# Four attention layers, self-attention stage: query rows placed by DMA instead of masked on GpSimd, and one factor fewer on VectorE

### Which function is being tuned?

```python
def _fq(x, delta, zp, n_bits):
    xi = _round_ste(x / delta) + zp
    xq = jnp.clip(xi, 0.0, 2.0 ** n_bits - 1.0)
    return (xq - zp) * delta

sim = jnp.einsum('bhid,bhjd->bhij', _fq(q, dq, 128.0, 8), _fq(k, dk, 128.0, 8)) * SCALE
attn = jax.nn.softmax(sim, axis=-1)
out = jnp.einsum('bhij,bhjd->bhid', _fq(attn, dw, 0.0, 8), _fq(v, dv, 128.0, 8))
```

### What was edited?

The queries of a head are copied by a DMA of 16 partitions x 256 bytes from `QT1` into their place in `QM`, which a VectorE memset has zeroed once; SyncE issues 16 such copies ahead of the stage and then one behind each transpose, ten steps ahead. The mask on GpSimd goes. The product of reciprocal and 1/step goes from VectorE, and GpSimd's rounding multiplies with both, in the two operations that its instruction had before.

```diff
+            def own_rows(k):
+                t, h = k // H, k % H
+                rows_ = slice(h % HH * HD, (h % HH + 1) * HD)
+                if t:
+                    sp.wait_ge(signal("sa_sp"), k - H + 1)
+                sp.dma_start(QM[rows_, h, :], QT1[rows_, h // HH, t * P:(t + 1) * P]).then_inc(signal(f"sa_qm{h}"), 16)
+            sp.wait_ge(signal("sa_zero"), 2)
+            sp.wait_ge(signal("a_q"), 6 * NCH)
+            for h in range(H):
+                own_rows(h)
             for k in range(SAH):
                 sp.wait_ge(signal("sa_rn"), k + 1)
                 if k >= SAR:
                     sp.wait_ge(signal("sa_pv"), k - SAR + 1)
                 sp.dma_start(PT[k % SAR], RN[k % SAN], transpose=True).then_inc(landed(k)[0], 16)
+                if H <= k + ROWS_LEAD < SAH:
+                    own_rows(k + ROWS_LEAD)
...
-                g.tensor_tensor(QM[:, h:h + 2, :], QT1[:, half, t * P:(t + 1) * P].unsqueeze(1).broadcast_to((P, 2, P)),
-                                head_of16[:, h % HH:h % HH + 2].unsqueeze(2).broadcast_to((P, 2, P)), ALU.mult).then_inc(signal("sa_qm"), 1)
...
-                pool.wait_ge(signal("sa_fac"), k + 1)
+                pool.wait_ge(signal("sa_rec"), k + 1)
...
-                g.tensor_scalar(RB[k % SAN], EX[:, k % SAB, :], rfac[:, k % SAB:k % SAB + 1], 1.0, ALU.mult, ALU.mult).then_inc(signal("sa_rn"), 1)
+                g.tensor_scalar(RB[k % SAN], EX[:, k % SAB, :], rrec[:, k % SAB:k % SAB + 1], inv[:, 3:4], ALU.mult, ALU.mult).then_inc(signal("sa_rn"), 1)
...
-                if h % 2 == 0:
-                    pe.wait_ge(signal("sa_qm"), k // 2 + 1)
+                pe.wait_ge(signal(f"sa_qm{h}"), 16 * (t + 1))
...
             v.memset(e_all[:, 0:SAN * S // 2], 0.0).then_inc(signal("sa_zero"), 1)
+            v.memset(et_all[:, 0:S], 0.0).then_inc(signal("sa_zero"), 1)
...
-            def sa_factor(k):
-                dve.wait_ge(signal("sa_rec"), k + 1)
-                v.tensor_scalar(rfac[:, k % SAB:k % SAB + 1], rrec[:, k % SAB:k % SAB + 1], inv[:, 3:4], None, ALU.mult).then_inc(signal("sa_fac"), 1)
```

More of the change, by code:

```diff
@@ L40 @@
 SAN = 4
+ROWS_LEAD = 10
 SAS = 3
@@ L200, in program @@
         rrec = sb("rrec", [P, SAB])
-        rfac = sb("rfac", [P, SAB])
         SP = ps("SP", [P, NG, 512])
@@ L505, in _ @@
             powers(signal("mv0"), T, 2, mv[0][:, :, 1], 1.0, 1e-5, TB, T)
-            def sa_mask(t, pair):
-                h, half = 2 * pair, 2 * pair // HH
-                g.tensor_tensor(QM[:, h:h + 2, :], QT1[:, half, t * P:(t + 1) * P].unsqueeze(1).broadcast_to((P, 2, P)),
-                                head_of16[:, h % HH:h % HH + 2].unsqueeze(2).broadcast_to((P, 2, P)), ALU.mult).then_inc(signal("sa_qm"), 1)
             def sa_bias(t):
@@ L515, in sa_round @@
             def sa_round(k):
-                pool.wait_ge(signal("sa_fac"), k + 1)
+                pool.wait_ge(signal("sa_rec"), k + 1)
                 if k >= SAN:
                     pool.wait_ge(*landed(k - SAN))
-                g.tensor_scalar(RB[k % SAN], EX[:, k % SAB, :], rfac[:, k % SAB:k % SAB + 1], 1.0, ALU.mult, ALU.mult).then_inc(signal("sa_rn"), 1)
+                g.tensor_scalar(RB[k % SAN], EX[:, k % SAB, :], rrec[:, k % SAB:k % SAB + 1], inv[:, 3:4], ALU.mult, ALU.mult).then_inc(signal("sa_rn"), 1)
             pool.wait_ge(signal("a_q"), 6 * NCH)
             pool.wait_ge(signal("sa_zero"), 1)
-            for pair in range(H // 2):
-                sa_mask(0, pair)
             for k in range(SAH):
@@ L527, in _ @@
                 sa_round(k)
-                if h % 2 and t < T - 1:
-                    sa_mask(t + 1, h // 2)
                 if h == 4:
@@ L1462, in _ @@
                     sa_reciprocal(k - REC_LAG)
-                if 0 <= k - REC_LAG < SAH:
-                    sa_factor(k - REC_LAG)
                 for off, emit in ((6, sa_residual), (7, sa_statistics), (8, sa_aggregate)):
```

### Where does the old version spend its time?

How to read it: one execution, slowest core, us unless ns; L and a number is a source line. 1 busy time by engine, 2 the same in 40 slices (tenths; PEclk the granted TensorE clock), 3 DMA queues, 4 the chain that set the end, 5 groups by cost and what they waited for, 6 DMA issues and landing times.

```text
span 1276.2 us, 19550 instructions
## 1 busy us (share of the span) xinstructions
PE 1006.7 (79%) x6991; PEld 583.4 (46%) x6991; DVE 873.3 (68%) x1465; ACT 703.1 (55%) x1384; POOL 600.5 (47%) x566
## 2 busy tenths in 40 slices
PE   4888878888899998777777777777745665799998
PEld 3656655565566665222232223322223443465565
DVE  2777999999722134788889999899846898412211
ACT  2456666565422224788888888888843454211110
POOL 2254353544500000688898889898842555200000
PEclk7789999999999999666667666667566777899999
DMA  7710001010000010397887887878850000000000
GB/s 200 186 12 1 1 22 51 18 50 1 1 1 1 0 67 1 85 163 160 160 166 160 162 161 166 159 159 172 153 97 1 1 1 1 1 17 1 16 16 17
DMA packets 308299, 89.49 MB, mean 70 GB/s; under 512 B 292396, under 2 KB 306670, under 8 KB 307950
## 3 DMA queue, kind: packets, MB, share of 16 engines
q1 hardware_dynamic: 308205, 88.28, 32.8%
HBM read 16.31 MB, written 4.83 MB: 17 GB/s over the span
## 4 chain that ended last, share of the span: by engine, by line
PE 35%; DVE 21%; POOL 17%; issue 15%; DMA 6%; POOLq 3%; ACT 3%; SPq 1%; DVEq 0%; ACTq 0%
POOL E L519 11%; PE MP L765 9%; PE SP L885 9%; DVE nmx L1435 6%; PE SP L786 4%; DVE mx L1218 4%; DVE sm L1235 3%; POOLq L444 3%; PE SP L814 2%; DMA AT<-E 2%; POOL ET L509 2%; DVE X L1257 2%; PE MP L700 2%; DMA QTr<-E 1%; DVE X L1262 1%
## 5 line engine op out<-in xcount | busy, mean ns | idle before, releaser
L519 POOL TENSOR_SCALAR E<-hT,rfac 128x1024 uint8<-128x1024 f32 x256 | 287.3, 1124 | 52.8 <-DVE rfac L1443 46.5
L1435 DVE TENSOR_REDUCE nmx<-SP 128x1 f32<-128x1024 f32 x171 | 207.7, 1215 | 14.9 <-PE SP L836 14.2
L1095 ACT ACTIVATE hT<-SP,nms 128x1024 f32<-128x1024 f32 x171 | 190.6, 1115 | 5.6
L836 PE MATMUL SP<-kq,ET 128*128 128x512 bf16 x342 | 149.8, 534 | 16.7 <-ACT hT L1095 12.9
L1001 ACT ACTIVATE ET<-TP 128x512 f32<-128x512 f32 (+3 forms) x192 | 95.4, 525 | 98.1 <-PE TP L667 97.5
L442 POOL TENSOR_TENSOR E<-E,rec 128x1232 f32<-128x1232 f32 x32 | 72.7, 2273 | 118.5 <-DVE rec L1240 85.4
L1218 DVE TENSOR_REDUCE mx<-SP 128x16 f32<-128x1232 f32 x64 | 91.4, 1428 | 41.5 <-PE SP L648 32.3
L442 POOL TENSOR_TENSOR hT<-hT,rec 128x1232 f32<-128x1232 f32 x32 | 73.2, 2287 | 90.1 <-DVE rec L1240 64.5
L885 PE MATMUL SP<-XT,big 128*128 128x512 f32 x256 | 110.6, 593 | 1.5 <-ACT XT L955 1.5
L1435 DVE TENSOR_REDUCE nmx<-TP 128x1 f32<-128x1024 f32 x85 | 103.3, 1215 | 8.5 <-PE TP L836 8.5
L509 POOL TENSOR_TENSOR ET<-kq,head_of 128x256 bf16<-128x256 bf16 x128 | 78.2, 614 | 48.3 <-DVE V L1428 48.3
(11 more groups left out here) (223 smaller groups left out, 2069.8 us busy)
## 6 DMA issues: line engine op xcount, KB each, us to landing
X<-in_x SPq DMA_DIRECT2D x4, 512.0 KB, 6.8
big<-in_L_xattn_W SPq DMA_DIRECT2D x2, 1024.0 KB, 9.8
scratch<-AT SPq DMA_DIRECT2D x4, 512.0 KB, 2.7
A<-scratch SPq DMA_DIRECT2D x2, 1024.0 KB, 5.4
big<-in_L_xattn_ff_w SPq DMA_DIRECT2D x1, 2048.0 KB, 7.5
out<-X SPq DMA_DIRECT2D x4, 512.0 KB, 2.9
w_L_xattn_ff_w<-in_L_xattn_ff_w SPq DMA_DIRECT2D x1, 1024.0 KB, 7.5
AT<-E SPq DMA_TRANSPOSE x64, 2.8
```

Of the source, the lines that this page charges most:

```text
L519: g.tensor_scalar(RB[k % SAN], EX[:, k % SAB, :], rfac[:, k % SAB:k % SAB + 1], 1.0, ALU.mult, ALU.mult).then_inc(signal("sa_rn"), 1)
L836: mm = pe.matmul(sa_bank[k % SAS][:, c, :], QM[:, h, :], KT1[:, h // HH, at:at + 512], start=True, stop=True)
L1095: s.activation(EX[:, i, :], sa_bank[k % SAS].rearrange("p a n -> p (a n)"), ACT.Exp, bias=nms[:, i:i + 1], scale=sim_reg, accum_out=rsum[: ...
L1435: v.tensor_reduce(nmx[:, k % SAB:k % SAB + 1], sa_bank[k % SAS].rearrange("p a n -> p (a n)"), AX, ALU.max, negate=True).then_inc(signal(" ...
```

### What were the times without the change?

| | |
|---|---|
| time, median of 3 (lowest to highest) | 1276.46 us (1274.03 to 1280.0) |
| the profiled execution's own time, its span | 1277.9 us, 1276.2 us |
| PE busy | 1006.7 us (79%) |
| VectorE (DVE) busy | 873.3 us (68%) |
| ScalarE (ACT) busy | 703.1 us (55%) |
| GpSimd (POOL) busy | 600.5 us (47%) |
| DMA queue q1, share of 16 engines over the span | 32.8% |

### What did the forecast say?

The issuing queue was to bound self-attention: 246 heads at 1.60 us and ten at about 1.45 give 408 us, 5 us less than now; first copies, waits and DMA load offset that, so likeliest 1277 us, range 1252 to 1306 us.

### Faster or slower?

The kernel now needs 8.2% more time.

The changed kernel takes 1380.09 us (median of 4, 1378.74 to 1383.31) against 1275.24 us before: ratio 1.0819, 95% interval 1.0783 to 1.0854, so 8% slower. The profiled execution has a span of 1381.6 us.

A forecast was written before the change was run, and what follows sets the result against it.

The forecast's parts named there:

- The queue as the new limit: Self-attention: VectorE falls to about 1.26 us, GpSimd to 1.14; the queue issuing transposes and copies limits at 1.60 us a head.
- The size of a copy's issue: SyncE's queue in self-attention: a copy holds it 0.25 us, next issue 0.29 us later; with a 1.305 us transpose, 1.60 us.
- The unfavourable case: Self-attention queue: a copy's issue costs 0.43 us under load, a head 1.74 to 1.78 us, about 1310 us; slower: 0.34.
- The favourable case: Self-attention queue: a copy's issue hides behind the transposes, kernel near 1246 us; faster by over 0.5%: 0.30.
- The gain without the copies' cost: Self-attention: relieving VectorE of 214 ns and GpSimd of 307 ns a head brings up to 48 us, likely some 30 us.
- The DMA engines as a risk: Self-attention: DMA engines, 80% busy already, get 256 more transfers; counted against the queue's 5 us gain, no separate size.

### Why was the prediction wrong?

**The main cause.** SyncE's queue issued one 1.25 us transpose for each of the 256 heads; the change puts a small copy behind nearly every one, and the copy holds the queue for 0.59 us, 0.69 us with the gap behind it. The pair repeats every 1.985 us where a head took 1.613 us, and 240 heads at 0.37 us more are 89 us of the 97 us by which the self-attention stage grew. Rounded rows, which had waited 0.03 us for the queue, waited 3.2 us (medians). Shown on the chip: with the 240 copies left out and everything else of the change kept, the kernel took 1258.7 us; with the copies alone, the factor back on VectorE, it took 1379.7 us; with the whole change 1380.1 us, against 1276.7 us for the kernel before beside the first two and 1275.2 us beside the third.

**The queue as the new limit: right.** The prediction said that VectorE and GpSimd would be relieved and that the queue issuing the transposes would become the limit. VectorE's busy time in 100 us of the stage fell from 91.6 to 65.8 us and GpSimd's from 89.8 to 61.1, while the queue became solid: 1.25 + 0.59 us of every 1.985.

**The size of a copy's issue: the step that failed.** The prediction took 0.25 us, and 0.29 us to the next issue, from the one-row loads at the kernel's start, and so 1.60 us a head, about the old pace. The copies took 0.59 and 0.69 us. The difference of 0.40 us, 240 times, is 96 us, nearly the whole error of 103 us. (The prediction also counted 246 copies behind transposes where there are 240; that is worth 1 us.) The unfavourable case that it named, 0.43 us and about 1310 us, was sized too low too.

The loads that served as a model were another kind of transfer: from HBM instead of SBUF, and written in one piece each instead of 16. The transposes on the queue are not the reason, since sixteen copies in a row ahead of the stage took 0.59 us each as well. Nor are bytes or the width of an element: copies of a sixteenth of the bytes (1376.5 us) and with four-byte elements (1376.3 us) took 0.59 us. Copies with their source in HBM took 0.42 us in a row, but 0.58 us behind a transpose (1374.2 us). All of them were written in 16 pieces. What share of the early loads' low price is owed to their single piece was not settled.

**The favourable case: wrong.** It was that a copy's issue might hide behind the transposes and bring 1246 us. Issues on one queue stand one behind the other in the trace, with gaps of 0.05 to 0.10 us and no overlap.

**The gain without the copies' cost: too large.** The prediction put it at some 30 us, because VectorE and GpSimd would be relieved. With neither masks nor the 240 copies the kernel gained 18 us (1258.7 against 1276.7 us), at 1.515 us a head. One part of that was not foreseen: the rounding on GpSimd went from 1124 to 1197 ns when its second operand became a column, 73 of the 307 ns that the mask gave back. With the factor moved alone and the masks kept, GpSimd's busy time rose to 92.6 us in 100 and the kernel gained only 0.3% (1273.4 us). What limits at 1.515 us was not separated: ScalarE was then busy 88.5 us in 100, the DMA engines 86%, and the transposes took 1.305 us of the queue for each head.

**The DMA engines as a risk: not it.** They were 80% busy before and the prediction feared more transfers on them. Their share fell to 61%, as the queue issued 99 heads in 200 us instead of 124.

**A solid queue, and the issue beside the landing.** In "Perfetto Trace Analysis", section on what "DMA-bound" means, the Trainium skill lists the issuing sequencer as a bound of its own, recognised by a track that is solid with DMA slices. The trace agrees: in the regular stretches slices fill (1.25 + 0.59) / 1.985 = 93% of the queue's time, while the DMA engines are 61% busy. In "DMA: Bandwidth & Descriptors", section on issuing engines not being separate queues, the Trainium skill calls the time to initiate a DMA "usually small relative to the DMA itself". Here it is not: 0.59 us of issue for a copy that lands 1.7 us after its issue began, and 1.25 us for a transpose that lands after 2.8 us.

### What carries over to other kernels?

Before work goes into small DMAs, add up the issue time of the queue that would carry them, per step, beside the busy time of the engines: a queue that already issues one transpose, 1.30 us with the gap behind it, in each 1.6 us step has room for 0.3 us, and the copy took 0.69. Take the price of an issue from transfers of the same kind, with the same source memory and as many pieces. Where the trace has none, make the range wider than the spread of the prices that it does have: here 0.25 to 0.43 us against a measured 0.59. Do not scale the price by bytes: a sixteenth of the bytes cost the same.

When engine shares and DMA share all fall and the time rises, look at the issuing queue's slices. If each starts where the one before it ended, and the work that each carries was done well before (3.2 us here), the queue sets the pace.

### What did the runs show of the hardware?

- The issue of a copy of 16 pieces behind a transpose took 0.58 to 0.59 us with pieces of 256 or 16 bytes, elements of 2 or 4 bytes, and SBUF or HBM as the source. Sixteen such copies in a row without transposes took 0.59 us each from SBUF (0.63 us with the gap) and 0.42 us each from HBM (0.46 us). Loads of 1 KB rows from HBM at the kernel's start took 0.25 us with one row or four and 0.30 us with eight.
- A copy of one row of 256 bytes was carried out as 16 pieces of 16 bytes, with as many packets, 32, as a copy of 16 such rows.
- GpSimd's two-operation rounding of 128 x 1024 elements took 1124 ns with one column and a constant and 1197 ns with two columns.
- TensorE's mean granted clock from 700 to 800 us, a mean over stretches at 1.2 GHz (0.5) and 2.4 GHz (1), was 0.64 before, 0.57 with the copies and 0.67 without them, while TensorE made the scores of 124, 99 and 132 heads in 200 us. The mean time of a product for the scores (the larger group of them on each page) was 534 ns before, 577 ns with the copies and 531 ns without them.
